# Four graph layers on eight cores: another opening, row sums of layer 1 on VectorE, and a root on ScalarE for the last tile

## The edit

- The order of `SCHEDULE` is a new one. The warm-up products `wm` are gone; the opening works on tile 0 (`ya`), with tile 1 (`yb`) after it.
- b2 and a are spread over partitions by transfers; b1 alone is still spread by products, now of its high and low parts (`bs`, `br`).
- The first piece of the weights is issued by the sync queue. The V part of the layer-3 weights is loaded as two pieces of its own, earlier; `adj` lands in another buffer, after both `S` steps.
- Layer 1: the exponentials go to a buffer of their own (`FE`), and a fused multiply-and-sum of VectorE with the adjacency (`ro`) gives the row sums in place of the product with ones.
- Last two tiles: the second last is scaled on ScalarE; the root of the last is taken by ScalarE and inverted by VectorE, in place of add and power on GpSimd.

```diff
 SCHEDULE (its opening and its end)
-h.0 wm.0 wm.1 S.0 br.0 hd.0 w.0 xb.0 rs1.0 br.1 tx.0 txe.0 txe.1 tx.1 wm.2 w.1 br.2 ya.0 yb.0 ya.1 ya.2 w.2 w.3 ya.3 h.1 relu.0 st1.0 yb.1
-yb.2 yb.3 relu.1 br.3 xb.1 tx.2 st1.1 txe.2 hd.1 wc.0 S.1 y1.2 ...
-... x4.5 av.7 z4.6 wo.6 wo.7 z4.7 x4.6 x4.7 rs5.7
+h.0 bs.0 rs1.0 S.0 hd.0 w.0 br.0 txe.0 w.1 w.2 tx.0 h.1 br.1 ya.0 rs1.1 w.3 ya.1 tx.1 txe.1 relu.0 st1.0 hd.1 ya.2 bv.0 ya.3 wc.0 S.1 gs.0
+tx.2 bv.1 relu.1 yb.0 st1.1 txe.2 t2e.0 xb.0 bv.2 rs1.2 txe.3 br.2 bv.3 xb.1 w.4 w.5 w.6 yb.1 gs.1 yb.2 w.7 w.8 rs1.3 u.0 yb.3 t2e.1 tx.3
+... wo.5 av.6 x4.5 rs5.6 bo.7 av.7 z4.6 rs5.7 z4.7 wo.6 x4.6 x4.7 wo.7
...
-    An = F[:, :, :].rearrange("p c (g j) -> p (c g) j", g=2)
+    An = adjacent[:, 0:GROUPS, :, :].rearrange("p a c j -> p (a c) j")
+    FE = adjacent[:, 2:4, :, :].rearrange("p a c j -> p (a c j)").rearrange("p (c j) -> p c j", j=P)
...
+    V_COLUMNS = ap["L3_Wqkv"].rearrange("(k p) (h i d) -> i p k h d", p=P, i=3, d=DHEAD)[2]
+    for i, k in enumerate((slice(0, 2), slice(2, 4))):
+        pieces.append((V_COLUMNS[:, k], raw2[i], Vh[:, k, :], Vl[:, k, :], None))
...
         load_columns(sp, 0)
         load_x(0)
+        load_weights(sp, 0)
         load_x(1)
...
+        sp.dma_start(b2_all, ap["L0_b2"].partition_broadcast(P)).then_inc(bias_in, 16)
+        sp.dma_start(wa_all[:, :], ap["L1_a"].partition_broadcast(P)).then_inc(bias_in, 16)
...
     def _(act):
-        for row, name, n in ((b1_all, "L0_b1", DH), (b2_all, "L0_b2", D), (wa_all, "L1_a", D)):
-            act.dma_start(row[0:1, 0:n], ap[name].rearrange("(o n) -> o n", o=1)).then_inc(rows_in, 16)
-        load_weights(act, 0)
+        act.dma_start(b1_rows, ap["L0_b1"].rearrange("(o n) -> o n", o=2)).then_inc(rows_in, 16)
...
-                act.activation(F[:, c, :], F[:, c, :], ACT.Exp, scale=8.0).then_inc(exp_ok, 1)
+                act.activation(FE[:, c, :], F[:, c, :], ACT.Exp, scale=8.0).then_inc(exp_ok, 1)
...
+        act.activation(Z[0], Z[0], ACT.Identity, bias=col(CH - 2, SHIFT), scale=col(CH - 2, RS)).then_inc(x4_ok, 1)
+        act.wait_ge(mv5, 2 * TILES)
+        act.activation(col(CH - 1, VE), col(CH - 1, MV + 1), ACT.Sqrt, bias=eps_of[:, 0:1]).then_inc(ve, 1)
...
+            if step == "ro":
+                dve.wait_ge(af_ok, n)
+                for h, half in enumerate(halfs):
+                    last = dve.tensor_tensor_reduce(FE[half, c, half], FE[half, c, half], An[half, t, :], 1.0, 0.0, ALU.mult, ALU.add, sm[half, c, RI:RI + 1])
+                last.then_inc(ri_ok, 1)
+                dve.wait_ge(ri_ok, 3 * n - 2)
+                dve.reciprocal(col(c, RI), col(c, RI)).then_inc(ri_ok, 1)
+                dve.wait_ge(ri_ok, 3 * n - 1)
+                dve.tensor_tensor(col(c, CI), col(c, RI), col_of(RSA, t), ALU.mult).then_inc(ri_ok, 1)
             if step == "t3e":
-                dve.wait_ge(t3_ps, n)
-                dve.reciprocal(col(c, RI), psB[c][:, 0:1]).then_inc(ri_ok, 1)
...
-            if step == "br":
-                pe.wait_ge(rows_in, 3 * 16)
-                row = (b1_all[0:1, 0:D], b1_all[0:1, D:DH], b2_all[0:1, :], wa_all[0:1, :])[t]
-                pe.matmul(BR_HOME[t], ones[0:1, 0:1].to_broadcast([1, P]), row, start=True, stop=True).then_inc(rows_ps, 1)
+            if step == "br" and t < 2:
+                alone(b1_split, 2)
+                for i, row in enumerate((b1_hi, b1_lo)):
+                    mm = pe.matmul(BR_HOME[t], row_of[:, t:t + 1].to_broadcast([2, P]), row, start=i == 0, stop=i == 1)
+                mm.then_inc(rows_ps, 1)
...
-            if step == "wm":
-                for k in range(3 if t else 8):
-                    pe.matmul(psA[3][:, 0:P], ident[:, :], ident[:, :], start=True, stop=True)
...
             if step == "t3":
-                pe.matmul(psB[c][:, 0:1], F[:, c, :], ones[:, 0:1], start=True, stop=True)
                 mix(psA[c], R[:, c, D:DH], F[:, c, :], KD).then_inc(t3_ps, 1)
```

More of the change, by code:

```diff
@@ L51 @@
[L51 to L54, removed]
@@ L63 @@
-x4.5 av.7 z4.6 wo.6 wo.7 z4.7 x4.6 x4.7 rs5.7
+h.0 bs.0 rs1.0 S.0 hd.0 w.0 br.0 txe.0 w.1 w.2 tx.0 h.1 br.1 ya.0 rs1.1 w.3 ya.1 tx.1 txe.1 relu.0 st1.0 hd.1 ya.2 bv.0 ya.3 wc.0 S.1 gs.0
+tx.2 bv.1 relu.1 yb.0 st1.1 txe.2 t2e.0 xb.0 bv.2 rs1.2 txe.3 br.2 bv.3 xb.1 w.4 w.5 w.6 yb.1 gs.1 yb.2 w.7 w.8 rs1.3 u.0 yb.3 t2e.1 tx.3
+t2.0 y1.2 bv.4 rs2.0 t2.1 xb.2 y1.3 w.9 ra.0 y2.0 rs2.1 relu.2 wa.0 st1.2 w.10 gs.2 y2.1 t2.2 relu.3 z1.0 t2.3 y2.2 sb.0 sb.1 gs.3 st1.3 p.0
+y2.3 rs2.2 t2e.2 t3.0 t3.1 u.1 rs3.0 z1.1 sb.2 p.1 u.2 y3.0 t2e.3 z1.2 f.0 xb.3 x1.0 ro.0 x1.1 rs2.3 f.1 xb.4 p.2 t3.2 tx.4 y3.1 y1.4 rs3.1
@@ new lines @@
+t3e.0 sb.3 ro.1 rs3.2 x1.2 xb.5 tx.5 rs1.4 f.2 y3.2 z2.0 t3e.1 txe.4 u.3 t3.3 x2.0 z1.3 p.3 z2.1 t3e.2 y1.5 f.3 relu.4 x1.3 tx.6 u.4 ro.2
+xb.6 rs1.5 txe.5 rs3.3 y3.3 x2.1 t3e.3 ro.3 xb.7 z2.2 st1.4 txe.6 gs.4 t2.4 y1.6 relu.5 st1.5 x2.2 gs.5 u.5 z2.3 tx.7 t2e.4 u.6 rs1.6 x2.3
+w.11 txe.7 relu.6 st1.6 z1.4 t2.5 rs2.4 y2.4 p.4 y1.7 gs.6 t2e.5 t2.6 rs1.7 relu.7 w.12 u.7 st1.7 t2e.6 z1.5 gs.7 w.13 p.5 sb.4 x1.4 y2.5
+t2.7 rs2.5 f.4 w.14 t2e.7 w.15 z1.6 rs2.6 x1.5 y2.6 f.5 ro.4 p.6 x1.6 w.16 z1.7 t3e.4 rs2.7 w.17 t3e.5 sb.5 f.6 y2.7 t3.4 ro.5 t3.5 sb.6 p.7
@@ new lines @@
+y3.4 x1.7 z2.4 t3e.6 y3.5 f.7 ro.6 t3.6 z2.5 rs3.4 m0.0 sb.7 y3.6 t3e.7 ro.7 t3.7 rs3.5 x2.4 z2.6 m0.1 x2.5 g0.0 y3.7 w.18 z2.7 rs3.6 m0.2
+w.19 g0.1 m1.0 w.20 rs3.7 m0.3 w.21 x2.6 x2.7 m1.1 rs4.0 w.22 w.23 g0.2 g0.3 g1.0 g1.1 m1.2 b3.0 m1.3 b3.1 m2.0 g1.2 g2.0 z3.0 m2.1 rs4.1
+g1.3 b3.2 m2.2 x3.0 g2.1 b3.3 z3.1 xp.0 x3.1 bo.0 m2.3 z3.2 rs4.2 g2.2 xp.1 g2.3 x3.2 z3.3 cm.0 x3.3 za.0 qk.0 xp.2 xp.3 s.0 s.1 bo.1 sm.0
+sm.1 qk.1 v.0 v.1 ta.0 s.2 ta.1 s.3 av.0 sm.2 rs4.3 v.2 av.1 rs5.0 rs5.1 z4.0 rs4.4 x4.0 wo.0 sm.3 rs5.2 wo.1 m0.4 ta.2 v.3 z4.1 g0.4 m0.5
@@ L64 @@
+ta.3 av.2 m1.4 g0.5 bo.2 b3.4 rs5.3 g1.4 x4.1 bo.3 av.3 m1.5 wo.2 wo.3 z4.2 z4.3 m2.4 m0.6 cm.1 g1.5 b3.5 z3.4 g2.4 rs4.5 rs4.6 x3.4 m0.7
+g0.6 g0.7 m2.5 rs4.7 m1.6 z3.5 m1.7 g2.5 b3.6 x3.5 g1.6 g1.7 m2.6 x4.2 xp.4 xp.5 x4.3 bo.4 m2.7 g2.6 g2.7 rs5.4 z3.6 bo.5 x3.6 qk.2 b3.7
+rs5.5 z3.7 x3.7 xp.6 s.4 xp.7 bo.6 s.5 v.4 sm.4 qk.3 ta.4 sm.5 v.5 s.6 s.7 av.4 ta.5 sm.6 v.6 z4.4 wo.4 sm.7 x4.4 v.7 av.5 ta.6 ta.7 z4.5
+wo.5 av.6 x4.5 rs5.6 bo.7 av.7 z4.6 rs5.7 z4.7 wo.6 x4.6 x4.7 wo.7
 """.split())]
@@ L99, in build @@
     QK = sb("QK", [P, 2 * KD, 2 * P])
-    ident, ones, mhalf, ln_ld = sb("ident", [P, P]), sb("ones", [P, 2]), sb("mhalf", [P, 1]), sb("ln_ld", [P, 1])
+    ident, ones, mhalf, eps_of, ln_ld = sb("ident", [P, P]), sb("ones", [P, 2]), sb("mhalf", [P, 1]), sb("eps_of", [P, 2]), sb("ln_ld", [P, 1])
     vectors = sb("vectors", [P, DH + 2 * D])
@@ L120, in build @@
     VE, RS, S, RI, CI, PZ = range(6)
-    QZ = 24
+    QZ, SHIFT = 24, 26
     MV, BN, NMX, NB, SUM, REC, RLA = 6, 8, 16, 24, 32, 40, 48
@@ L137, in build @@
     VEC_HOME = 0
+    b1_rows, b1_hi, b1_lo = F[0:2, :, :].rearrange("p c j -> p (c j)"), Th[0:2, CH - 1, D:DH], Tl[0:2, CH - 1, D:DH]
+    row_of = Tl[0:2, 2, 0:2]
     def by_graph(bank2, h):
         return bank2[:, h, 0:CH * HX].rearrange("p (c i) -> p c i", c=CH)
-    BR_HOME = (psB[0], psB[1], psA[3], psB[3])
+    BR_HOME = (psB[0], psB[1])
     def flat2(W, k):
@@ L169, in build @@
     PLAIN = len(pieces)
-    V_PIECES = PLAIN + KD
+    QK_PIECES = PLAIN + KD
     raw_qkv = [W.rearrange(pattern) for W, pattern in (
@@ L237, in heads @@
         return W.rearrange("p (h d) -> p h d", d=DHEAD)
[L240 removed]
+    consts_ok, ident0, S_zero, AA_zero = sems("consts_ok ident0 S_zero AA_zero")
     vec_in, cols_ps, cols_sb, bv_ok, v_ps, v_sb, wac_ok = sems("vec_in cols_ps cols_sb bv_ok v_ps v_sb wac_ok")
[L242 removed]
+    rows_in, rows_ps, rows_sb, masks_in, AT_in, adj_in, rsa_ok, bias_in, b1_split = sems("rows_in rows_ps rows_sb masks_in AT_in adj_in rsa_ok bias_in b1_split")
     load_in = [sem(f"load_in{i}") for i in range(FIRST)]
@@ L280, in load_weights @@
     def load_weights(queue, i):
+        if FIRST <= i < LATE:
+            for k in range(2):
+                queue.dma_start(pieces[i][1][:, k, :].rearrange("p (h d) -> p h d", d=DHEAD), pieces[i][0][:, k]).then_inc(loaded(i)[0], 16)
+            return
         queue.dma_start(pieces[i][1], pieces[i][0]).then_inc(loaded(i)[0], 16)
@@ L297, in loaded @@
             return load_in[i], 16
+        if i < LATE:
+            return load_in[i - FIRST], 3 * 16
         if i < PLAIN:
-            return load_in[i - FIRST], 2 * 16
-        return (load_in[i - PLAIN], 3 * 16) if i - PLAIN < KD - 1 else (load_in[W2_PIECES], 2 * 16)
+            return load_in[i - LATE], (4 if i < LATE + 2 else 2) * 16
+        return (load_in[i - PLAIN], (5 if i < PLAIN + 2 else 3) * 16) if i - PLAIN < KD - 1 else (load_in[W2_PIECES], 2 * 16)
     @block.sync
@@ L352, in _ @@
             load_weights(sp, i)
+        sp.wait_ge(S_ps, GROUPS)
         sp.dma_start(An[:, :, :], ap["adj"][:, :, :]).then_inc(adj_in, 16)
@@ L358, in _ @@
```

(84 more changed lines are left out.)

29 lines of the change are left out of this document (6 added, 23 removed).

## The computation

```python
def hypergraph_conv(x, adj, W, b):
    H = (adj != 0).astype(x.dtype)
    w = adj.reshape(N, -1)[:, :C]
    xw = jnp.einsum('ncd,hd->nch', x, W)
    Dn = jnp.einsum('nce,ne->nc', H, w);  Dn = jnp.where(Dn > 0, 1.0 / Dn, 0.0)
    Be = H.sum(axis=1);                   Be = jnp.where(Be > 0, 1.0 / Be, 0.0)
    m = Be[:, :, None] * jnp.einsum('nce,nch->neh', H, xw)
    return Dn[:, :, None] * jnp.einsum('nce,neh->nch', H, m) + b
# layer 0: h = layer_norm(relu(conv(x, adj, W1, b1)));  y = conv(h, adj, W2, b2) + x

# layer 1
y = x @ w
s = y @ a
A = s[..., :, None] + s[..., None, :]
A = jnp.tanh(A / 8.0) * 8.0
A = jnp.where(A >= 0, A, 0.1 * A)
A = jnp.exp(A) * A_shape
A = A / jnp.sum(A, axis=-1, keepdims=True)
A = A * jnp.sum(A_shape, axis=-1, keepdims=True)
out = A @ x @ w
```

## Where the time went without the edit

| what | value |
|---|---|
| two timed runs | 372.41 and 390.56 us, median 381.49 |
| the profiled execution | 372.28 us, its span 370.5 us (slowest core; the eight span 365.4 to 370.5) |
| TensorE busy | 360.3 us, 97% |
| VectorE busy | 251.8 us, 68% |
| ScalarE, GpSimd busy | 133.3 us (36%), 94.3 us (25%) |
| chain that ended last | TensorE 96%, VectorE 2%, ScalarE 1% |
| longest wait of TensorE in the waits | 1.6 us, before its first product |
| transfers in the busiest slices (9 to 28 us) | 292 and 302 GB/s |

### One profiled run, no edit

The page is one execution under the profiler, slowest core; times in us unless marked ns, Lnnn a source line. Parts: engine busy times, 40 slices in busy tenths (PEclk is TensorE's granted clock), DMA queues, the critical chain, the costliest instruction groups (busy, mean ns, idle before and its releaser), DMA issues.

```text
span 370.5 us, 6149 instructions; the slowest of 8 cores (365.4 to 370.5 us)
## 1 busy us (share of the span) xinstructions
PE 360.3 (97%) x2351; PEld 310.1 (84%) x2351; DVE 251.8 (68%) x482; ACT 133.3 (36%) x330; POOL 94.3 (25%) x134
## 2 busy tenths in 40 slices
PE   8999989999999999999999999999999999999994
PEld 6787868888888888788888899878888889899883
DVE  3658999977696978898555825189635566351985
ACT  2616426221332352645432323445322230261620
POOL 1105023424043277992000540002050101000011
PEclk9589999999999999999999999999999999999999
DMA  7994310052000136133510100000000000000002
GB/s 182 292 302 120 116 57 0 2 199 75 11 27 4 38 125 209 58 140 109 115 32 28 43 3 4 0 2 28 32 12 2 28 2 29 2 3 0 2 31 85
DMA packets 12420, 23.63 MB, mean 64 GB/s; under 512 B 2259, under 2 KB 3171, under 8 KB 12390
## 3 DMA queue, kind: packets, MB, share of 16 engines
q1 hardware_dynamic: 11776, 22.29, 19.5%
q10 hardware_dynamic: 614, 0.93, 0.9%
HBM read 19.02 MB, written 4.19 MB: 63 GB/s over the span
## 4 chain that ended last, share of the span: by engine, by line
PE 96%; DVE 2%; ACT 1%; issue 0%; POOL 0%; POOLq 0%; DVEq 0%
PE ps L943 19%; PE ps L944 19%; PE ps L947 19%; PE ps L937 14%; PE ps L1091 4%; PE ps L1093 4%; PE ps L1092 4%; PE ps L1116 2%; PE ps L998 2%; PE ps L1007 1%; PE ps L1011 1%; PE ps L1014 1%; PE ps L1110 1%; PE ps L979 1%; PE ps L1102 1%; PE ps L1071 1%
## 5 line engine op out<-in xcount | busy, mean ns | idle before, releaser
L425 POOL TENSOR_SCALAR sm<-sm 128x1 f32<-128x1 f32 x40 | 14.0, 350 | 209.5 <-DVE sm L719 170.7
L631 DVE TENSOR_TENSOR Tl<-ps,Th 128x512 fp32r<-128x512 f32 x72 | 48.1, 682 | 25.9 <-ACT Th L599 9.5
L943 PE MATMUL ps<-W2h,Th 128*128 128x512 f32 x96 | 38.7, 403 | 0.7 <-ACT Th L565 0.7
L944 PE MATMUL ps<-W2l,Th 128*128 128x512 f32 (+1 forms) x100 | 38.0, 382 | 0.0
L943 PE MATMUL ps<-W1h,Th 128*128 128x512 f32 x80 | 31.8, 397 | 0.0
L944 PE MATMUL ps<-W1l,Th 128*128 128x512 f32 x80 | 31.2, 390 | 0.0
L427 POOL TENSOR_TENSOR sm<-sm,mhalf 128x1 f32<-128x1 f32 x40 | 26.1, 652 | 3.3
L581 ACT ACTIVATE R<-R 128x512 f32<-128x512 f32 x16 | 10.0, 631 | 40.5 <-DVE R L835 40.5
L947 PE MATMUL ps<-W2h,Tl 128*128 128x512 f32 x96 | 24.4, 389 | 0.0
L612 ACT ACTIVATE E<-E,sm 128x64 f32<-128x64 f32 x64 | 21.4, 337 | 6.4 <-DVE sm L872 6.4
L835 DVE TENSOR_TENSOR R<-ps,E 128x512 f32<-128x512 f32 x16 | 10.8, 688 | 17.1 <-PE ps L947 14.3
(11 more groups left out here) (218 smaller groups left out, 930.0 us busy)
## 6 DMA issues: line engine op xcount, KB each, us to landing
X<-in_x SPq DMA_DIRECT2D x8, 256.0 KB, 5.2
E<-in_L_W SPq DMA_DIRECT2D x4, 512.0 KB, 6.7
x<-R SPq DMA_DIRECT2D x8, 256.0 KB, 2.3
X<-x SPq DMA_DIRECT2D x8, 256.0 KB, 2.7
out<-E SPq DMA_DIRECT2D x7, 256.0 KB, 2.0
E<-in_L_W1T SPq DMA_DIRECT2D x3, 512.0 KB, 10.3
E<-in_L_Wqkv SPq DMA_DIRECT2D x2, 768.0 KB, 4.7
AA<-in_L_W2T SPq DMA_DIRECT2D x2, 512.0 KB, 12.4
```

The source lines that it names most:

```text
L425: pool.tensor_scalar(col(c, VE), col(c, MV + 1), eps, None, ALU.add).then_inc(ve, 1)
L631: return dve.tensor_tensor(lo, full, hi.bitcast(F32), ALU.subtract)
L943: pe.matmul(dst, hi[k], W[0][k], start=k == 0, stop=False)
L944: pe.matmul(dst, hi[k], W[1][k], start=False, stop=False)
```

## Forecast, written ahead of the run

The prediction took TensorE to bound the kernel and summed 3 + 1 + 0.6 + 1 - 0.5, about 5 us, off 372.4 us to give 367.0 us, with 361.5 to 372.5 us in 8 of 10 cases.

## Measured

The edit saved 2.2% of the run time.

The changed kernel takes 364.15 us (median; 363.69 to 364.42 us), the kernel before 372.4 us: ratio 0.9775, 95% interval 0.9758 to 0.9792, so 2.25% or 8.2 us faster. On another chip the ratio was 0.977 (0.9728 to 0.9812). Some executions of either kernel have cores held at a granted clock of 0.81 for much of the time; their times are left out, and a kernel that has no other times is read by those of its cores that were not held.

What follows compares the result with a forecast made beforehand.

Steps and rivals of the forecast that it cites:

- TensorE bounds the kernel, so a gain must come from its start, its end, or products taken off it: Whole kernel: TensorE busy 97% of the span, 96% of the chain of waits its own; only these three places can gain.
- The opening saves 3 us: Start of layer 0: warm-ups and two of four broadcasts dropped, tile 0 alone; 3 us saved after transfers and low clock.
- smaller stalls near 48 and 55 us give 1 us: Around 48 and 55 us: smaller stalls may give 1 us.
- 24 products at twice their time: Opening: a clock still low doubles the time of 24 products, taking back part of the 5 us from an earlier start.
- The first product comes near 10 us: Opening: the first real product of layer 0 expected near 10 us, where it began at 15.28 us before.
- Without warm-ups the clock may stay low: First two tiles: the clock stays low through both, part of the case ending at about 380 us.
- The row sums save about 1 us: Row sums by products: 2.3 us of TensorE busy time, overlapped, so about 1 us saved on the chain.
- The root on ScalarE saves 0.6 us at the end: Between aggregate and last scaling, 1.2 us: root on ScalarE and reciprocal on VectorE remove about 0.6 us.
- VectorE costs 0.5 us: From 40 to 60 us: 6 us of added VectorE work, minus what it sheds, may make TensorE wait; 0.5 us set against.
- The strongest way to be slower, VectorE as the limit after a front moved forward,: From 30 to 80 us: low clock, then VectorE limits, costing 8 us more than saved, about 380 us; over 2% slower 0.05.

## Review

### Why the prediction missed, and why the kernel is faster

The prediction gave 367.0 us within 361.5 to 372.5 us and "within 2%" as the likeliest; the kernel takes 364.15 us, 2.25% faster (ratio 0.9775, interval 0.9758 to 0.9792). The time lies in the range, the direction is right, and the likeliest class was missed: the sum of savings was about 5 us where 8.2 us were measured.

**The main cause** has two halves of about the same size. They meet at the second tile's W2 products, the point by which both kernels have done the same work; the slowest core reaches it at 56.30 us before and at 52.69 us after.

Ahead of it 3.6 us are won. The new opening works on tile 0 alone; it takes 6.4 us of warm-up products and 2.7 us of broadcasts off TensorE, which in return waits 4.8 us longer and spends 0.7 us more on mixing products that now run at the low clock. Putting one part back shows what the new opening rests on: with b1 spread by one-row float32 products again the kernel took 365.9 us instead of 364.2 us, and with the first two tiles taken in pairs again 369.4 us. But these prices hold in the new order only, and need not add up. In the old order, leaving out the warm-ups alone made the kernel slower, and spreading b2 and a by transfers alone brought nothing.

Behind that point 3.85 us are won, and on every core (308.4 to 310.8 us up to the last product before, 304.9 us after). With the product with ones put back this stretch took 306.7 us and the kernel 365.7 us, so 1.5 to 1.8 us are the row sums. The other 2.1 us come with the rest of the change; by the traces they are a wait of 0.8 us that is gone and products of the same number that start closer together, but which part of the new order does it was not tried. The end gives the last 0.56 us.

Step by step:

- *TensorE bounds the kernel, so a gain must come from its start, its end, or products taken off it.* This is the step that failed. It left out that a new order also changes the stretch between start and end. Of the 3.85 us won there, 1.7 us are the product with ones and the products behind it, 0.8 us a wait that is gone, 0.5 us each the broadcasts of the scores and the transposes of attention, at the same number of products, and some 0.4 us the remaining products. The prediction had 1 us for the sums there and, with 0.5 us taken off for VectorE, less than nothing for the rest.
- *The opening saves 3 us, and smaller stalls near 48 and 55 us give 1 us.* 4 us forecast and 3.6 us measured ahead of the W2 products, the size right in part by luck. One part was not seen: b1's form, 1.7 us, as the prediction counted only the two broadcasts that were dropped. The stalls gave nothing: those of 0.65 and 0.78 us are gone, but two of 1.0 us came at 31 and 38 us, where VectorE is busy 11.61 of 12 us. And the low clock was counted as a price, 24 products at twice their time, but against the slowest core before it is none: that core ran its first 12 layer-0 products at half speed as well, and the first 48 took it 13.82 us, after the change 13.80 us, at the full clock 11.1 us. The other cores do pay it: the median core won only 0.9 us ahead of the W2 products.
- *The first product comes near 10 us.* 11.26 us on the slowest core, 4.0 us earlier than before and not 5.
- *Without warm-ups the clock may stay low.* It did, until 13.9 to 17.5 us, but then rose once and for all, on every core. The Trainium skill, "TensorE: Matmul & The Clock Gate", section "What's actually happening", says that "the default state is throttled, and activity releases the throttle". The traces agree: where nothing ran before 5.9 us, the products started at half speed, and after waits of 5.2 and 5.7 us in two experiments they did again. That warm-ups cost the kernel before their time did not hold: leaving them out of it, and nothing else, gave cores of 370.2 to 372.1 us where the same cores had taken 365.4 to 368.3 us, and the slowest was 1.6 us behind the slowest before, since the first broadcasts then took 3.77 us instead of 1.98 us and the first layer-0 product came at 16.05 us. Put back into the changed kernel's idle first microseconds, they gave 363.7 to 364.1 us, no change: the quickest core ended 1.5 us earlier, the slowest hardly.
- *The row sums save about 1 us.* 1.5 us by experiment. The busy time of the product (2.3 us) overstates it by its overlap, but the products behind it were slower too: 7.72 us from start to start with it, 7.25 us without.
- *The root on ScalarE saves 0.6 us at the end.* Right: from the aggregate to the last scaling 0.59 us instead of 1.15 us.
- *VectorE costs 0.5 us.* Not seen as such: the fused sums and their two small operations added 3.2 us of busy time and not 6 us, and with them taken off VectorE the kernel was slower. VectorE does end one new wait of 1.0 us, but at 38 us; between 40 and 60 us, where the forecast had it, TensorE is now busy throughout.
- *The strongest way to be slower, VectorE as the limit after a front moved forward,* did not come true in the changed kernel, but is real. With b2 and a spread by transfers in the old order, and GpSimd's additions moved late, the kernel took 377.7 us: TensorE reached its first W2 product early, and waited 5.7 us for VectorE, whose operations were slowed beside GpSimd's. The new order gives VectorE tile 0 early (20.63 us; in pairs it was 24.45 us).

What stays open: why six of eight cores lost the clock again at 8.5 to 10.9 us in the kernel before and one of them for so much longer. The traces show when, not why that core. Nor was it tried which move in the new order shortens the broadcasts of the scores and the transposes, or what pairs would cost with another sequel.

### What to carry to other kernels

With eight cores read the opening on the core that sets the time, not on any core: here the slowest before ran its first 12 layer-0 products at half clock and took 13.8 us for 48 where the others took 11.1 us, so what looked like a price (no warm-ups) cost the metric nothing. Then split the kernel at a point by which both versions have done the same work, and compare the stretches on all cores: here it showed that half of the gain lay where the prediction had put 0.5 us. Where TensorE bounds an opening and VectorE is close behind, look at when the first tile reaches VectorE, and keep products at hand that need nothing of VectorE; in pairs, with none left, TensorE waited 5.2 us. Judge a broadcast by its form as well as its number: at the low clock two one-row float32 products cost 4.0 us, the same rows as high and low parts 2.3 us.

### What the hardware showed that I had not expected

- A wait costs more than itself: during waits of 5.2 us and 5.7 us on TensorE the granted clock fell to 0.5, stayed there for 6.8 us, and eight products of 128 columns took 2.05 us instead of 1.05 us.
- GpSimd and VectorE get in each other's way: beside three GpSimd additions and a subtraction, two pairs of VectorE operations took 3.43 and 3.49 us instead of 1.53 and 1.41 us. The Trainium skill, "SBUF — State Buffer", section "SBUF: two separate sides", has a port pair that the two share as an exclusive lock when VectorE reads two operands from SBUF and GpSimd reads SBUF too. The trace agrees: all the stretched operations read two tiles from SBUF, and in the kernel before, beside a GpSimd subtraction, an operation that reads one tile from PSUM kept its 0.74 us while one that reads two from SBUF took 1.08 us instead of 0.69 us.
- A product costs more behind one of another kind: with the one-column float32 product in between, 64 aggregation products took 0.47 us longer.
